# Output stage of a transformer block: the router softmax of a batch is placed one batch later in the engines' order

## The diff under test

On DVE `soft_scores(n - 1)` now runs in iteration n, between `scale(n + 3, 0)` and `moments_of(n + 2)`; before, `soft_scores(n)` ran at the iteration's end. On ACT the exponents of batch n-1 are taken in iteration n, after the copies of the transposes of batch n and before `norm(n + 2)`. On PE `turn(0)` stands ahead of the loop and `turn(n + 1)` at the end of iteration n. The softmax of the last batch follows the loops. No arithmetic is changed.

```diff
--- before.py
+++ after.py
@@ -1247,8 +1247,8 @@
                 if n < 2:
                     project_out(n, n)
             pe.wait_ge(const_in, 48)
+            turn(0, 0)
             for n in range(B):
-                turn(n, n % BUFS)
                 if n + 3 < B:
                     widen(n + 3, 0)
                 if n + 2 < B:
@@ -1256,6 +1256,8 @@
                 if n + 3 < B:
                     widen(n + 3, 1)
                 route(n)
+                if n + 1 < B:
+                    turn(n + 1, (n + 1) % BUFS)
 
         @block.scalar
         def _(act):
@@ -1273,6 +1275,10 @@
                                                scale=rstd[:, v, t:t + 1])
                 ins.then_inc(xn_done, 1)
 
+            def exponents(n):
+                act.wait_ge(soft, SOFT * n + 3)
+                nc.scalar.activation(expd[:], logits[:], ACT.Exp).then_inc(exp_done, 1)
+
             act.wait_ge(heads_in, 16)
             nc.scalar.activation(heads[:], heads_f[:], ACT.Identity).then_inc(heads_kept, 1)
             norm(0)
@@ -1282,10 +1288,11 @@
                     act.wait_ge(turn_done, HC * n + c + 1)
                     after(act, r_done, n)
                     nc.scalar.activation(xT[:, c], m_turn[:, c], ACT.Identity).then_inc(turned, 1)
-                act.wait_ge(soft, SOFT * n + 3)
-                nc.scalar.activation(expd[:], logits[:], ACT.Exp).then_inc(exp_done, 1)
+                if n:
+                    exponents(n - 1)
                 if n + 2 < B:
                     norm(n + 2)
+            exponents(B - 1)
 
         @block.vector
         def _(dve):
@@ -1365,16 +1372,18 @@
             for n in range(B):
                 if n + 3 < B:
                     scale(n + 3, 0)
+                if n:
+                    soft_scores(n - 1, (n - 1) % BUFS)
                 if n + 2 < B:
                     moments_of(n + 2)
                 if n + 3 < B:
                     scale(n + 3, 1)
-                soft_scores(n, n % BUFS)
                 o = n // OCT + 1
                 if n % OCT == 1 and o < octets:
                     invert(o)
                 if n % OCT == 3 and o < octets:
                     cut_up(o)
+            soft_scores(B - 1, (B - 1) % BUFS)
 
 
 def choose(nc, io, NT, ctx, sem, passed, scores, scores_out, chosen, d_scores, d_floor, load_expert):
```

## What the kernel has to compute

```python
def reference(x, ...):                       # x [32, 512, 256, 4]
    h = einsum('bhid,oi,od->bho', x, weighted_sum, weight)       # [32, 512, 256]
    h = h + attention(layernorm(h)) @ Wo + bo                    # 16 heads of 16
    return h + ffn(layernorm(h))

def ffn(x):
    xf = x.reshape(-1, 256)
    scores = softmax(xf @ router_w + router_b)                   # 8 experts
    G, idx = top_k(scores.T, 512)                                # each expert takes 512 rows
    h1 = relu(einsum('ekh,ehf->ekf', xf[idx], w1) + b1)
    eo = einsum('ekf,efh->ekh', h1, w2) + b2
    return zeros_like(xf).at[idx.reshape(-1)].add(eo * G[..., None])
```

## Where the time went without the edit

| | |
|---|---|
| median of 3 runs | 4811.66 us (4803.9 to 4813.41) |
| the profiled execution's own time | 4809.79 us |
| its span in the profile | 4808.0 us |
| busy over the span | PE 93%, DVE 72%, ACT 55%, POOL 38% |
| output stage, 4058 to 4364 us: busy | PE 263.5, DVE 223.5, ACT 136.4, POOL 95.5 us of 306 |
| granted TensorE clock in that stretch | 0.85 of full speed |
| the same, 4310 to 4338 us | 1.00 |

### Profiler output for the unedited kernel

One profiled execution on the slowest core, in us unless ns is written; L12 is line 12 of the kernel. 1 busy time (PEld: TensorE's weight loads), 2 busy tenths in 40 slices (PEclk: granted clock), 3 DMA queues, 4 the chain that ended last, 5 costly groups with the idle time before them and its releaser, 6 DMA issues. The chain is left out here.

```text
span 4808.0 us, 91708 instructions
## 1 busy us (share of the span) xinstructions
PE 4480.5 (93%) x30068; PEld 3212.5 (67%) x30068; DVE 3471.2 (72%) x9116; ACT 2664.8 (55%) x5083; POOL 1837.8 (38%) x4431
## 2 busy tenths in 40 slices
PE   6999999699999999999999999999999997883599
PEld 5777777367677767677777767777777775673466
DVE  3333333288898988988988888889989886776511
ACT  1222222267777777777777777777777773441121
POOL 1222222244444444444444444444444442330032
PEclk9999999799999999999999999999999998885599
DMA  5888888899999999999999999999999995662033
GB/s 166 280 280 280 278 278 282 267 403 390 394 394 394 395 393 394 390 395 393 396 391 393 395 394 392 393 394 396 393 394 395 394 383 181 211 204 85 9 93 83
DMA packets 610802, 1540.33 MB, mean 320 GB/s; under 512 B 50723, under 2 KB 270291, under 8 KB 544723
## 3 DMA queue, kind: packets, MB, share of 16 engines
q1 hardware_dynamic: 601430, 1523.26, 85.1%
q0 software_dynamic: 6144, 8.52, 1.0%
q10 hardware_dynamic: 2816, 3.41, 0.3%
HBM read 753.82 MB, written 781.21 MB: 319 GB/s over the span
## 5 line engine op out<-in xcount | busy, mean ns | idle before, releaser
L984 ACT ACTIVATE a_probsT<-a_ps_m_t 128x512 f32<-128x512 f32 x2048 | 1227.5, 607 | 826.4 <-PE a_ps_m_t L924 826.4
L1046 DVE CUSTOM_DVE_ANT_1 a_scored<-a_ps_m_s,a_bias 128x512 f32<-128x512 f32 x2048 | 1399.5, 683 | 294.0 <-PE a_ps_m_s L915 281.5
L924 PE MATMUL a_ps_m_t<-a_ident,a_scored 128*128 128x128 f32 x8192 | 1256.7, 276 | 0.5 <-ACT a_probsT L984 0.5
L924 PEld LDWEIGHTS a_ps_m_t<-a_ident,a_scored 128*128 128x128 f32 x8192 | 934.9, 141 | 433.2 <-DVE a_scored L1053 431.2
L978 ACT ACTIVATE a_skew_in<-a_ps_m_tab 128x512 f32<-128x512 f32 x2048 | 1126.3, 615 | 62.9 <-PE a_ps_m_tab L901 37.4
L1053 DVE TENSOR_SCALAR a_scored<-a_scored,a_top_of 128x512 f32<-128x512 f32 x2048 | 1033.8, 525 | 0.0
L870 POOL TENSOR_SCALAR_AFFINE_SELECT a_bias<-a_bias 128x128 f32<-128x128 f32 (+2 forms) x2560 | 966.3, 404 | 35.1
L861 POOL COPY a_bias<-a_high 128x128 f32<-128x128 f32 (+1 forms) x1024 | 365.1, 386 | 1564.0 <-DMA a_bias<-d_skew 1564.0
L915 PE MATMUL a_ps_m_s<-a_ident,a_bias 128*128 128x128 f32 x5120 | 895.3, 273 | 0.0
L915 PEld LDWEIGHTS a_ps_m_s<-a_ident,a_bias 128*128 128x128 f32 x5120 | 688.9, 141 | 178.0 <-issue 1.2
L911 PE MATMUL a_ps_m_s<-a_stack 128*128 128x512 bf16 x2048 | 777.7, 380 | 0.9 <-DVE a_top_of L1046 0.5
(11 more groups left out here) (192 smaller groups left out, 3549.7 us busy)
## 6 DMA issues: line engine op xcount, KB each, us to landing
d_skew<-a_skew_in SPq DMA_DIRECT2D x512, 1024.0 KB, 8.3
a_bias<-d_skew SPq DMA_DIRECT2D x512, 896.0 KB, 9.3
a_stack<-d_stack SPq DMA_DIRECT2D x256, 512.0 KB, 10.0
p_xt<-in_xT SPq DMA_DIRECT2D x31, 2048.0 KB, 10.4
d_stack<-p_extra SPq DMA_DIRECT2D x64, 512.0 KB, 3.2
d_ctx<-a_ctx_sb SPq DMA_DIRECT2D x128, 256.0 KB, 8.7
d_stack<-p_part_q SPq DMA_DIRECT2D x64, 384.0 KB, 3.0
d_stack<-p_part_k SPq DMA_DIRECT2D x64, 384.0 KB, 3.6
```

Of the source, the lines that this page charges most:

```text
L924: mm = pe.transpose(m_t[:, k % 2, t * P:(t + 1) * P], scored[:, hh % SCORED, t, k * P:(k + 1) * P], ident[:])
L984: nc.scalar.activation(turned_at(hh // GH, hh % GH, k), m_t[:, k % 2], ACT.Exp, scale=SCALE).then_inc(turned, 1)
L1046: nc.vector.tensor_tensor_reduce(split(scored[:, hh % SCORED, t]), split(m_s[:, t % 2]), extra, 1.0, -3.0e38, ALU.add, ALU.max, top_of[:, ...
```

## Forecast, written ahead of the run

It took PE's spread and projection, then DVE's addition, moments and second scaling, to bind at 10.08 us a batch. Full-clock batches lose 6 us, cut-ups 4, inversions return 2: about 8 us lost, 4820 us, range 4809 to 4838.

## On the chip

Run time stayed within half a per cent, up by 0.38%.

| | before | after |
|---|---|---|
| median | 4806.06 us (8 runs, 4798.51 to 4813.41) | 4826.05 us (8 runs, 4821.26 to 4827.69) |
| span of the profiled execution | 4808.0 us | 4823.4 us |
| from the addition of batch 2 to that of batch 31 | 287.1 us | 295.6 us |
| batches of 8.4 us in it | 4 | 0 |
| from the addition of batch 31 to the next stage's first load | 24.1 us | 25.9 us |

The changed kernel is slower. The medians lie 20.0 us apart; the ratio of the times is 1.0038, with a 95% interval of 1.0029 to 1.0047, which is 18 us (14 to 23). Batches are counted from 0.

What follows compares the result with a forecast made beforehand.

Steps and rivals of the forecast that it cites:

- no change: Whole kernel: the time stays within 0.2% of the kernel before, chance 0.47.
- Steady batches gain and lose nothing: Middle of the output stage: new loop through DVE, GpSimd and ACT about 10.0 us, no longer than PE's 10.08 us.
- The share product: Softmax on DVE: 1.52 us before, ending as GpSimd's addition did; taken as 0.2 us with GpSimd idle.
- Four batches at full clock: Near the output stage's end: some four batches of 8.4 us go to 10.0, about 6 us lost.
- The three cut-ups: DVE, now ahead of the softmax and inside the GpSimd addition: about 1.5 us each, 4 us more.
- The three inversions: DVE: they hide in its new wait for ACT and give back 2 us or so.
- the prediction's strongest way to no loss: Low clock comes less often, or inversions give back all their cost, six us in all: ends near 4808 us.
- The rest of the kernel is unchanged: Outside the output stage's steady batches, cut-ups and inversions: the sum held no term for it.
- The clock as the main doubt: PE's clock may dip more as PE waits longer; no size given, outside the loss of about 8 us.

## Afterwards

### Why the prediction was right in its direction and short in its size

The prediction was 4820 us (range 4809 to 4838), 8 us above the 4811.66 us that it took for the kernel before. Measured are 4826.05 against 4806.06 us, in its range, with a difference of 18 us (14 to 23). That the forecast time came so near is in part luck: the three runs that it started from had a median 5.6 us above that of all eight. It gave slower 0.45 and no change 0.47: it saw the mechanism and did not trust it enough.

The main cause of the loss: the softmax of the batch before now stands ahead of the residual addition and moments on DVE, with its exponents behind normalising and copies on ACT. This closed a loop of addition, moments, power, normalising, copies, exponents, rest of the softmax and next addition, and it is 9.88 us long even when TensorE has its full clock. With TensorE held at full clock by doubled transposes most batches of the changed kernel still took 9.89 us, and the kernel 4827.28 us in all. In the order of before a batch at full clock takes 8.39 us. Every such batch loses about 1.5 us, and the batches at low clock gain nothing.

- *Steady batches gain and lose nothing* (a new loop of about 10.0 us against the old one of 10.08). The terms as written, 4.5, 3.4, 1.0, 0.8, 0.2, 0.1 and 0.2, add up to 10.2 us and not to 10.0; measured were 9.88. Batches at low clock took 10.13 instead of 10.08 us, with TensorE's projection still ending 0.18 us behind the softmax.
- *The share product (the exponents times the inverse of their sum) falls from 1.52 to 0.2 us in its new place.* It did, 191 ns in all 32 batches. Had it kept its 1.5 us, the loop would be about 11.2 us, an estimate (9.88 + 1.33). The Trainium skill, "SBUF — State Buffer", section "SBUF: two separate sides", says that GpSimd and a DVE operation with two SBUF inputs take one port pair as an exclusive lock, where GpSimd's operation reads SBUF; the traces agree, as the product ended 0.05 us behind GpSimd's addition before, and ran in 0.19 us once GpSimd was idle.
- *Four batches at full clock go to 10.0 us, 6 us lost.* This is the step that failed, as a term mis-sized: the four came from one trace, and the number differs with each execution. They cost 6.6 us against that trace. A second trace of the same kernel had 10 of them, and its 29 batches took 278.2 instead of 287.1 us. Against the two traces the changed kernel's 295.6 us are 8.5 and 17.3 us longer. The last of the 29 batches, 7.81 us before and 9.93 after, was not in the sum.
- *The three cut-ups (five DVE operations each, which split the inverse sums of the next batches) cost 1.5 us each.* Their batches took 10.98 us where before they took 10.29, so 2 us in all for the three and not 4. Of the five operations it was one cast that was held up: it took 2.46 us while GpSimd added the bias, where it takes 0.43 alone. The subtraction ahead of it had begun 0.09 us before GpSimd's addition, and the other came behind it. The two batches behind each cut-up, 9.57 to 9.92 us before, took 9.89 to 10.46 after; these six lost 2 us more that the sum did not have. The timeline of the changed kernel:

```profile
4093.78 0.69 DVE L1310 TENSOR_TENSOR o_inverse<-o_inverse,o_parts 128x512 f32<-128x512 f32 x1
4093.87 2.80 POOL L1184 TENSOR_TENSOR o_h_in<-o_h_in,o_bo_row 128x1024 f32<-128x1024 f32 x1
...
4094.50 2.46 DVE L1312 CAST o_parts<-o_inverse 128x512 bf16<-128x512 f32 x1
```

- *The three inversions (a reciprocal of 3.35 us on DVE) hide and give back 2 us or so.* They hide, and gave back more: each made a batch of 10.79 and one of 11.09 us before, 21.9 together; the same two take 20.0 to 20.3 us after, 5.1 us in all for the three. That they would give back all of their 6 us was the prediction's strongest way to no loss, near 4808 us. It nearly came true and the kernel was slower all the same; the prediction's own terms give 4816 us for it and not 4808.
- *The rest of the kernel is unchanged.* Left out of the sum were 1.8 us at the stage's end: routing of the last batches waits for the softmax of the batch before, which now comes behind another batch's normalising. TensorE's timeline of the changed kernel, both waits released by the softmax's last operation:

```profile
4364.79 3.56 PE L1237 MATMUL o_ps_m_r<-o_wr,o_xT 128*128 128x8 f32 x16 [7.07 <-DVE scores L1359]
...
4371.89 3.55 PE L1237 MATMUL o_ps_m_r<-o_wr,o_xT 128*128 128x8 f32 x16 [1.75 <-DVE scores L1359]
```

- *The clock as the main doubt.* The granted clock of the stage fell from 0.87 to 0.83 (4060 to 4350 us), but this was a small cost. With each transpose issued twice it was 0.94 over the same stretch and 1.00 in the steady batches, which took 9.89 instead of 10.13 us. Three batches in which the clock fell again took 11.36 us, with the doubled transposes in them, and the kernel's time stayed the same. By these lengths the low clock cost the changed kernel some 5 us at most, an estimate.

That the forecast loss of 8 us agrees with the 8.5 us of the 29 batches in the first trace is luck as well. Against that trace the full-clock batches lost 6.6 us, the last batch 2.1, the cut-ups 2.1, the batches behind them 2.1 and the nine others 0.8, and the inversions gave back 5.1. The prediction had 6, nothing, 4, nothing, nothing and 2.

Together 8.5 to 17.3 us from the batches and 1.8 from the end make 10 to 19 us, against 14 to 23 measured. Between the first pair of profiled executions lie 15.4 us; 4.5 of these arose ahead of batch 2, 1.9 of them ahead of the stage's first addition, where the program is the same, and 2.6 in the stage's first two batches. That they belong to the change is not shown: the start of the stage's first addition differed by 8 us between the eight traces. The second trace of the kernel before was 16.7 us shorter than that of the changed one: it reached batch 2 later by 3.3 us, took 17.3 us less over the 29 batches, and gained the rest behind them. How many full-clock batches the kernel before has on average is open; two traces gave 4 and 10.

The loop was confirmed from both sides. With the exponents ahead of the copies on ACT the floor fell to 8.93 us and the kernel to 4815.51 us. With three more exponent instructions, 0.36 us, it rose to 10.25 us a batch and 4834.42 us; in the kernel before the same instructions changed nothing that can be told from noise (ratio 1.0001, 0.9989 to 1.0013). And with three more transposes in the kernel before, 17 of its 29 batches took 8.39 us and the kernel 4794.3 against 4806.99 us: without that loop a batch follows TensorE's clock.

### What to carry to other kernels

Work that fills an engine's wait is free only as long as nothing behind it in that engine's order is on the path: before moving it ahead of critical work, follow what it waits for on the other engines, and add up the loop that this closes over a batch. Where the bound of today moves with the clock, compare the new loop with the bound at full clock, not with the average one, and take the share of such batches from more than one trace. Two traces of the unchanged kernel differed here by 8.9 us in the stage, half of the effect, though by 1.3 us in all.

### What the runs showed of the hardware

- A little more work can make TensorE's work faster. In the kernel before, batches of 10.08 us, with a wait of 0.87 us ahead of the first spread of the inverse sums, went with a granted clock near 0.83, part of each batch at 1.2 GHz. With three repeated transposes (a run of 1.40 in place of 1.07 us) the wait was 0.18 us and the clock 1.00, and the kernel took 4794.3 against 4806.99 us (3 to 16 us less by the interval). The Trainium skill, "TensorE: Matmul & The Clock Gate", section "What's actually happening", says that activity releases the throttle, which this agrees with.
- The length of the waits alone did not decide the clock. In the changed kernel with all transposes doubled TensorE waited 1.00 and 0.67 us in a batch of 9.89 us and was granted 1.00. What decides it is open.
- The low clock can come and go in the same program from one execution to the next. Of 54 executions of the kernel before, the 6 with a mean granted clock of 0.956 took 4813 us in the median, the 15 with 0.959 took 4802. The kernel before spread over 4799 to 4818 us in 26 runs beside one another; the changed one, whose batches take 9.88 us at full clock and 10.13 with part of them at the low one, over 4821 to 4828 us in 8.
- Four exponent instructions in a row on ACT, 128x32 each, started 0.12 us apart where one alone takes 0.23 us.
